# Attention pass: the mapped q is split in two by POOL, numerator and denominator become three-pass products, and DVE maps q first in its step

## The chip, the cores and the metric

One core of a Trainium2 chip runs the whole program. The metric is the device time of one execution in microseconds, the median of several runs. The engines are named as the profile names them: PE is TensorE (the matmuls; PEld are its weight loads), DVE is VectorE, ACT is ScalarE, POOL is GpSimd, and SP issues the large DMAs.

## The reference

The program computes two "metaformer" layers over x, of shape (4, 128, 256, 256), four images with 128 channels. The change touches only the first half of the first layer, a linear attention:

```python
q = einsum('oc,bchw->bohw', q_w, layer_norm_over_channels(x)) + q_b
Q = elu(q) + 1                                     # per head of 16 channels
KV, ksum = K^T V / S, K.sum(axis=tokens)           # from a subsampled x, small
Z = 1 / (Q . ksum + 1e-6)
out = (Q . KV) * Z * S
x = x + proj_w @ out + proj_b
```

For each image KV and ksum are spread out to two 128x128 matrices that are zero outside the heads' blocks. The numerator Q . KV and the denominator Q . ksum are then each one 128x128 product over all tokens. The same pass also layer-norms the new x, multiplies it by the next layer's W, and collects batch statistics of the result. What follows (a recurrence over tokens, spectral gating, a mixture of experts) is not touched.

## The kernel before

The stage is `attention_pass`. All tokens of the four images are cut into 512 tiles of 512 tokens; a tile is 128 partitions (channels) by 512 columns. Eight tiles make one load of x from HBM (2 MB, two buffers), 16 tiles make a turn, and there are 32 turns; an image has 8 turns. The loop is written by hand for each engine: step k of an engine does the work of tile k - lag for several lags, in the order in which its `step` function lists them, and the engines meet only through semaphores. `locate(r, k, lag, TILES)` gives the tile of a lag; `wait` is a semaphore wait that is left out where its value is not positive. So the order in each engine's `step` is the order of its queue.

A tile t goes through the engines so (lags in brackets):

- DVE copies x to fp32r, x_high [0, line 82 through `high_part`]; POOL subtracts, x_low = x - x_high [0, line 401]. The matmul operands in fp32r are half of the number each: the high part is rounded, the low part is the rest. `split_product` (line 85) then builds a product from three passes: w_high times low, w_high times high, w_low times high. Where w_low is None (the centering matrix is exact in fp32r) there are two.
- PE centers x into pc [1], ACT squares it [1], PE averages the squares into pvar [3], ACT takes Ln and Exp for rstd [3]. PE makes q in pq in three passes [3].
- DVE scales, qs = pq * rstd [4, line 529]. ACT makes exp(qs + b) in qe and relu(qs + b) in qs [4, lines 485 and 486]. DVE maps, qe = min(qe, 1) + qs, which is elu + 1 [5, line 534].
- PE multiplies the mapped q by the two matrices of the image, both in f32: pden = kvd[:, C:2C] with qe (line 457) and pnum = kvd[:, 0:C] with qe (line 459) [5]. In f32 a product of 512 columns shows as two matmul instructions. Before them it waits for kvd (`kvd_ready`, once per turn), for the map (`q_mapped`) and for ACT to have read the last pden.
- ACT makes 1/den from pden by Ln and Exp in att [6, lines 473 and 475], DVE multiplies by pnum [6, line 540], PE projects into ppr [7, line 420], DVE adds bias and x into x1 [7, line 549].
- DVE rounds x1 to x1_high [8, line 82 again, shown under the name ap_x_high], POOL subtracts for x1_low [8, line 389, shown as ap_x_low], PE centers [9], ACT squares, PE averages and multiplies by W in three passes into pw [11], ACT makes rstd1 [11], DVE scales into wx and takes batch statistics [12, lines 563 and 567].

PE's order within a step is pc, ppr, pvar, pvar1, pc of x1, pq, pw, pden, pnum. ACT's is Ln and Exp of the denominator, square, Exp and Relu of q, Ln and Exp of rstd, square of x1, Ln and Exp of rstd1. DVE's is x_high, qs, the map, att, x1, x1_high, wx, statistics. POOL's is x1_low, then at the first tile of a turn the copy of kvd (line 396), then x_low. The copy of kvd waits for `num_ready` of all tiles of the turn before, since the products read the buffer that it overwrites.

SP loads x into one of two halves of a turn's buffer as soon as DVE has written the last x1 of the eight tiles that the half held, and stores x1 and wx.

pc, pvar, pq, pden, pnum, ppr, pvar1 and pw are one PSUM tensor of 512 columns each. qs, qe, att, rstd have two slots each, x_high and x_low four.

Of the kernel before, what the change touches and what calls it, by code (L numbers as in the profile page):

```python
# [15 lines left out]
F32R = mybir.dt.float32r  # L16
# [6 lines left out]
TILE = 512  # L23
# [290 lines left out]
def attention_pass(nc, d, g):  # L314
# [4 lines left out]
    with Scope(nc, "ap") as s:  # L319
# [9 lines left out]
        kvd = s.sb("kvd", [128, 2 * C])  # L329
        pc, pvar, pq, pden, pnum, ppr, pvar1, pw = map(s.ps, "pc pvar pq pden pnum ppr pvar1 pw".split())  # L330
# [52 lines left out]
        def _(pool):  # L383
            def step(r, k):
                if at := locate(r, k, 8, TILES):
                    turn, slot, t = at
                    pool.wait_ge(high1_ready, t + 1)
                    wait(pool, w_ready, t - 3)
                    nc.gpsimd.tensor_tensor(by_windows(x1_low, slot), tile_of(x1, slot), by_windows(x1_high, slot),  # L389
                                            ALU.subtract).then_inc(low1_ready, 1)  # L390
                at = locate(r, k, 4, TILES)
                if at and at[1] == 0:
                    turn, slot, t = at

                    wait(pool, num_ready, turn * PERIOD)
                    nc.gpsimd.tensor_copy(kvd[:], g["kvden"][:, bass.ds(turn // (PAIRS // B) * (2 * C), 2 * C)]).then_inc(kvd_ready, 1)
# [9 lines left out]
        def _(pe):  # L406
            def step(r, k):
# [43 lines left out]
                if at := locate(r, k, 5, TILES):  # L451
                    turn, slot, t = at
                    if slot == 0:
                        pe.wait_ge(kvd_ready, turn + 1)
                    pe.wait_ge(q_mapped, t + 1)
                    wait(pe, lnd_ready, t)
                    mm(pden[:], kvd[:, C:2 * C], qe[:, slot % 2], start=True, stop=True).then_inc(den_ready, 1)
                    wait(pe, att_ready, t)
                    mm(pnum[:], kvd[:, 0:C], qe[:, slot % 2], start=True, stop=True).then_inc(num_ready, 1)
# [54 lines left out]
        def _(dve):  # L514
            v = nc.vector

            def step(r, k):
                if at := locate(r, k, 0, TILES):
# [11 lines left out]
                if at := locate(r, k, 5, TILES):  # L530

                    turn, slot, t = at
                    dve.wait_ge(q_exped, t + 1)
                    v.scalar_tensor_tensor(qe[:, slot % 2], qe[:, slot % 2], 1.0, qs[:, slot % 2], ALU.min, ALU.add
                                           ).then_inc(q_mapped, 1)
# [1310 lines left out]
```

## Time and profile before

| what | us |
|---|---|
| median of 3 runs | 9851.64 (9835.8 to 9852.14) |
| the profiled execution | 9846.15 |
| its span, first to last instruction | 9844.5 |
| attention pass, first to last x_high or x1_high cast | 328.2 to 3825.6 |
| busy over the whole span: PE, DVE, ACT, POOL | 8387.2, 7020.7, 6195.9, 4439.9 |
| mean granted TensorE clock | 0.919 |

The span is what the hardware profiler saw from the first to the last instruction. An engine's busy time is the sum of its instructions; ends of matmuls are modelled, so that a pipelined stream of them shows overlapping instructions, and their starts are the better measure. In the order of time a row gives the start, the length, the engine and the line of the source, the output and its inputs with their shapes, and in brackets how long the engine was idle before the instruction and whose work ended that. An instruction that starts early and waits inside (for a port, or for its operands) is shown as long, not as idle time.

### The profile page before, as it was taken

The page shows a single profiled execution, that of the slowest core. Times are in us where ns is not written, and L with a number is a line of the kernel's source. Part 1 is how long each engine was busy: PE and PEld are TensorE (multiplying, and loading weights), DVE is VectorE, ACT ScalarE, POOL GpSimd, SP SyncE. Part 2 cuts the span into 40 slices and gives each one's busy share as a digit, 9 for nine tenths or more (in the row PEclk, how much of TensorE's full clock was granted, in tenths as well). Part 3 has the DMA queues.
Part 4 walks back from the last instruction along what each step waited for, and adds up shares of the span by engine and source line. Part 5 has one row for each costly group of instructions (what it writes and reads, how often), then busy time and mean ns, then how long its engine had stood idle before and what let it go on. Part 6 is the DMA issues. An engine that isn't in the chain of part 4 may idle for free. (4 is left out here: it accounts for less than half of the span.)

```text
span 9844.5 us, 126260 instructions
## 1 busy us (share of the span) xinstructions
PE 8387.2 (85%) x29618; PEld 4862.4 (49%) x29618; DVE 7020.7 (71%) x12239; ACT 6195.9 (63%) x10583; POOL 4439.9 (45%) x3542
## 2 busy tenths in 40 slices
PE   6899999999999998898889698897899999985500
PEld 3455555555555554444444387787533333335400
DVE  2687788778878887898999666466698999982100
ACT  2698898888888887888888511111377777760000
POOL 0233333333333332777777432023377677751144
PEclk8999999999999999999999899999999999995555
DMA  3366666666666666566666401100488888873355
GB/s 123 84 121 111 119 111 119 111 119 111 120 111 119 111 119 171 242 275 267 252 260 275 175 10 61 70 34 37 146 251 235 248 252 249 243 223 107 39 2 2
DMA packets 1474717, 1436.34 MB, mean 146 GB/s; under 512 B 278370, under 2 KB 1394978, under 8 KB 1444962
## 3 DMA queue, kind: packets, MB, share of 16 engines
q1 hardware_dynamic: 1346466, 1431.67, 54.7%
q10 hardware_dynamic: 110592, 0.44, 1.5%
q0 software_dynamic: 17408, 1.35, 0.3%
q8 instruction: 102, 1.67, 0.1%
q14 instruction: 149, 1.21, 0.0%
HBM read 692.40 MB, written 740.32 MB: 146 GB/s over the span
## 5 line engine op out<-in xcount | busy, mean ns | idle before, releaser
L389 POOL TENSOR_TENSOR ap_x_low<-ap_x,ap_x_high 128x512 fp32r<-128x512 f32 x512 | 664.2, 1297 | 2084.9 <-DVE ap_x_high L82 2084.9
L1457 POOL TENSOR_TENSOR es_x<-es_rr,es_up 128x512 f32<-128x512 f32 x512 | 733.3, 1432 | 433.7 <-DVE es_up L1398 433.7
L82 DVE CAST ap_x_high<-ap_x 128x512 fp32r<-128x512 f32 x1024 | 763.4, 746 | 220.2 <-PE ap_pq L90 130.4
L90 PE MATMUL ap_pc<-ap_x_low,g_cen_high 128*128 128x512 f32 x1024 | 803.8, 785 | 79.6 <-POOL ap_x_low L401 78.0
L959 POOL TENSOR_TENSOR rn_xr<-rn_xr,rn_xn 128x512 f32<-128x512 f32 x512 | 649.4, 1272 | 419.7 <-DVE rn_xn L870 419.7
L401 POOL TENSOR_TENSOR ap_x_low<-ap_x,ap_x_high 128x512 fp32r<-128x512 f32 x512 | 660.2, 1290 | 337.7 <-DVE ap_x_high L82 337.7
L1466 POOL TENSOR_SCALAR es_v<-es_vv 128x260 f32<-128x260 f32 x512 | 579.4, 1132 | 221.3 <-DVE es_vv L1408 216.0
L753 PE MATMUL rn_pv<-rn_wy,g_VT 128*128 128x256 f32 x2160 | 549.6, 417 | 132.5 <-DVE rn_xn L870 115.3
L954 POOL TENSOR_TENSOR rn_xr<-rn_xr,rn_wy 128x2048 f32<-128x2048 f32 x128 | 580.6, 4574 | 97.5 <-ACT rn_wy L909 97.5
L1324 PE MATMUL es_pc<-es_x,g_cen 128*128 128x512 f32 x1024 | 577.8, 646 | 31.9 <-POOL es_x L1457 31.9
L1244 POOL TENSOR_TENSOR sg_yb<-sg_work 128x256 f32<-128x256 f32 (+1 forms) x136 | 142.7, 1049 | 992.4 <-DVE sg_work L1212 992.4
L1340 PE MATMUL es_pg<-es_x,g_qcWcGc 128*64 128x512 f32 x1024 | 550.3, 619 | 27.9 <-DVE es_lg L1418 27.8
L1398 DVE SCALAR_TENSOR_TENSOR es_up<-es_vv,es_v 128x256 f32<-128x256 f32 x1024 | 549.6, 577 | 21.4 <-issue 12.5
L809 DVE SCALAR_TENSOR_TENSOR rn_pv<-rn_wy,g_bnss,rn_pv 128x256 f32<-128x256 f32 x1088 | 494.0, 489 | 98.9 <-PE rn_pv L753 77.9
L774 PE MATMUL rn_pvar<-rn_sq,g_ones 128*128 128x512 f32 x1024 | 524.4, 599 | 42.1 <-ACT rn_sq L926 42.1
L1329 PE MATMUL es_pvar<-es_sq,g_ones 128*128 128x512 f32 x1024 | 528.9, 598 | 36.8 <-ACT es_sq L1365 36.7
L1535 POOL DMA_DIRECT2D out_dram<-ea_new x512 | 275.6, 538 | 630.3 <-DVE ea_new L1723 329.0
L909 ACT ACTIVATE rn_wy<-rn_pv,g_bnss 128x256 f32<-128x256 f32 x1088 | 491.7, 482 | 95.9 <-DVE rn_pv L809 93.9
L549 DVE SCALAR_TENSOR_TENSOR ap_x<-ap_ppr,g_cols,ap_x 128x256 f32<-128x256 f32 x1024 | 448.9, 481 | 142.3 <-PE ap_ppr L420 101.3
L540 DVE TENSOR_TENSOR ap_att<-ap_pnum,ap_att 128x512 f32<-128x512 f32 x512 | 354.1, 692 | 273.2 <-ACT ap_att L475 272.2
L425 PE MATMUL ap_pvar<-ap_sq,g_ones 128*128 128x512 f32 x1024 | 541.0, 611 | 0.4 <-ACT ap_rstd L491 0.4
L420 PE MATMUL ap_ppr<-ap_att,g_projT 128*128 128x512 f32 x1024 | 537.6, 607 | 0.0
(234 smaller groups left out, 22455.5 us busy)
## 6 DMA issues: line engine op xcount, KB each, us to landing
rn_wy<-s_wxs SPq DMA_DIRECT2D x34, 4096.0 KB, 15.9
ap_x<-in_x SPq DMA_DIRECT2D x64, 2048.0 KB, 9.1
s_x1s<-ap_x SPq DMA_DIRECT2D x64, 2048.0 KB, 21.8
s_wxs<-ap_wx SPq DMA_DIRECT2D x64, 2048.0 KB
rn_xr<-s_x1s SPq DMA_DIRECT2D x32, 4096.0 KB, 12.2
s_rs<-rn_xr SPq DMA_DIRECT2D x32, 4096.0 KB, 11.3
es_rr<-s_rs SPq DMA_DIRECT2D x64, 2048.0 KB, 19.4
out_dram<-es_x SPq DMA_DIRECT2D x64, 2048.0 KB, 13.9
```

The lines of the kernel that those rows point to most:

```text
L82: return eng.tensor_copy(out, x)
L90: m = nc.tensor.matmul(out, w, x, start=(i == 0), stop=(i == len(parts) - 1))
L389: nc.gpsimd.tensor_tensor(by_windows(x1_low, slot), tile_of(x1, slot), by_windows(x1_high, slot), ALU.subtract).then_inc(low1_ready, 1)
L401: nc.gpsimd.tensor_tensor(x_low[:, slot % 4], x_line(slot), x_high[:, slot % 4], ALU.subtract).then_inc(low_ready, 1)
L753: mm(pv[i], g["VT"][:], rhs, start=True, stop=True).then_inc(product_ready[i], 1)
L954: t(xr[:, half, c], xr[:, half, c], wy[:, half, c], ALU.add).then_inc(x2_ready, 1)
L959: t(flat(xr, half)[:, c], flat(xr, half)[:, c], xn[:, u % 4], ALU.add).then_inc(r_ready, 1)
L1324: mm(pc[slot % 2][:], g["cen"][:], line(x3, slot), start=True, stop=True).then_inc(centered, 1)
L1340: mm(pg[slot % 2][rows, :], g["qcWcGc"][:, 2 * C:2 * C + EXPERTS], line(x3, slot), start=True, stop=True).then_inc(gate_ready, 1)
L1398: m = v.scalar_tensor_tensor(up[:, slot % 2, :, :, odd], vv[:, slot % 2, :, 1:n + 1], 0.75, v25[:, slot % 2, :, 2 * odd:2 * odd + n], ALU. ...
L1457: nc.gpsimd.tensor_tensor(line(x3, slot).rearrange("p (j w i) -> p j w i", w=WINDOWS, i=WIN), rr[:, half, :, slot % SUP].rearrange("p w (i ...
L1466: nc.gpsimd.tensor_scalar(v25[:, slot % 2], vv[:, slot % 2], 0.25, None, ALU.mult).then_inc(v25_ready, 1)
```

## The change

POOL gets a new piece of work, first in its step: once DVE has mapped q (lag 5), it rounds qe to fp32r (`qm_high`) and subtracts (`qm_low`), each with two slots. pden and pnum are then built by `split_product` from the two parts of q and the two parts of kvd, three passes each, and PE waits for `mapped_low` rather than `q_mapped`. At the first tile of a turn POOL, after its copy of kvd, also rounds it (`kvd_high`) and subtracts (`kvd_low`); `kvd_ready` is given by the last of the three. `wait_alone` is a wait followed by an instruction that only raises an otherwise unused semaphore (`passed`), so that the wait stands by itself in the queue. On DVE the map of q moves from third to first in the step, ahead of the cast that makes x_high and its waits.

```diff
--- before.py
+++ after.py
@@ -327,6 +327,10 @@
         x_high, x_low, x1_high, x1_low = map(four, "x_high x_low x1_high x1_low".split())
         high_ready, low_ready, high1_ready, low1_ready = s.sems("high_ready low_ready high1_ready low1_ready")
         kvd = s.sb("kvd", [128, 2 * C])
+        kvd_high, kvd_low = (s.sb(nm, [128, 2 * C], F32R) for nm in ("kvd_high", "kvd_low"))
+        qm_high, qm_low = (s.sb(nm, [128, 2, TILE], F32R) for nm in ("qm_high", "qm_low"))
+        kvd_in, kvd_rounded, mapped_high, mapped_low, passed = s.sems(
+            "kvd_in kvd_rounded mapped_high mapped_low passed")
         pc, pvar, pq, pden, pnum, ppr, pvar1, pw = map(s.ps, "pc pvar pq pden pnum ppr pvar1 pw".split())
         centered, squared, var_ready, ln_ready, rstd_ready = s.sems("centered squared var_ready ln_ready rstd_ready")
         q_ready, q_scaled, q_exped, q_mapped, kvd_ready = s.sems("q_ready q_scaled q_exped q_mapped kvd_ready")
@@ -382,6 +386,14 @@
         @block.gpsimd
         def _(pool):
             def step(r, k):
+                if at := locate(r, k, 5, TILES):
+                    turn, slot, t = at
+                    wait(pool, num_ready, t - 1)
+                    wait_alone(pool, q_mapped, t + 1, passed)
+                    high_part(nc.gpsimd, qm_high[:, slot % 2], qe[:, slot % 2]).then_inc(mapped_high, 1)
+                    pool.wait_ge(mapped_high, t + 1)
+                    nc.gpsimd.tensor_tensor(qm_low[:, slot % 2], qe[:, slot % 2], qm_high[:, slot % 2], ALU.subtract
+                                            ).then_inc(mapped_low, 1)
                 if at := locate(r, k, 8, TILES):
                     turn, slot, t = at
                     pool.wait_ge(high1_ready, t + 1)
@@ -393,7 +405,11 @@
                     turn, slot, t = at
 
                     wait(pool, num_ready, turn * PERIOD)
-                    nc.gpsimd.tensor_copy(kvd[:], g["kvden"][:, bass.ds(turn // (PAIRS // B) * (2 * C), 2 * C)]).then_inc(kvd_ready, 1)
+                    nc.gpsimd.tensor_copy(kvd[:], g["kvden"][:, bass.ds(turn // (PAIRS // B) * (2 * C), 2 * C)]).then_inc(kvd_in, 1)
+                    wait_alone(pool, kvd_in, turn + 1, passed)
+                    high_part(nc.gpsimd, kvd_high[:], kvd[:]).then_inc(kvd_rounded, 1)
+                    pool.wait_ge(kvd_rounded, turn + 1)
+                    nc.gpsimd.tensor_tensor(kvd_low[:], kvd[:], kvd_high[:], ALU.subtract).then_inc(kvd_ready, 1)
                 if at := locate(r, k, 0, TILES):
                     turn, slot, t = at
                     pool.wait_ge(high_ready, t + 1)
@@ -452,11 +468,13 @@
                     turn, slot, t = at
                     if slot == 0:
                         pe.wait_ge(kvd_ready, turn + 1)
-                    pe.wait_ge(q_mapped, t + 1)
+                    pe.wait_ge(mapped_low, t + 1)
                     wait(pe, lnd_ready, t)
-                    mm(pden[:], kvd[:, C:2 * C], qe[:, slot % 2], start=True, stop=True).then_inc(den_ready, 1)
+                    split_product(nc, pden[:], kvd_high[:, C:2 * C], kvd_low[:, C:2 * C], qm_high[:, slot % 2],
+                                  qm_low[:, slot % 2]).then_inc(den_ready, 1)
                     wait(pe, att_ready, t)
-                    mm(pnum[:], kvd[:, 0:C], qe[:, slot % 2], start=True, stop=True).then_inc(num_ready, 1)
+                    split_product(nc, pnum[:], kvd_high[:, 0:C], kvd_low[:, 0:C], qm_high[:, slot % 2],
+                                  qm_low[:, slot % 2]).then_inc(num_ready, 1)
             run_steps(pe, TILES, 12, step)
 
         @block.scalar
@@ -515,6 +533,12 @@
             v = nc.vector
 
             def step(r, k):
+                if at := locate(r, k, 5, TILES):
+
+                    turn, slot, t = at
+                    dve.wait_ge(q_exped, t + 1)
+                    v.scalar_tensor_tensor(qe[:, slot % 2], qe[:, slot % 2], 1.0, qs[:, slot % 2], ALU.min, ALU.add
+                                           ).then_inc(q_mapped, 1)
                 if at := locate(r, k, 0, TILES):
                     turn, slot, t = at
                     if slot % SUP == 0:
@@ -527,12 +551,6 @@
                     dve.wait_ge(q_ready, t + 1)
                     wait(dve, q_mapped, t - 1)
                     v.tensor_tensor(qs[:, slot % 2], pq[:], rstd[:, slot % 2], ALU.mult).then_inc(q_scaled, 1)
-                if at := locate(r, k, 5, TILES):
-
-                    turn, slot, t = at
-                    dve.wait_ge(q_exped, t + 1)
-                    v.scalar_tensor_tensor(qe[:, slot % 2], qe[:, slot % 2], 1.0, qs[:, slot % 2], ALU.min, ALU.add
-                                           ).then_inc(q_mapped, 1)
                 if at := locate(r, k, 6, TILES):
                     turn, slot, t = at
                     dve.wait_ge(z_ready, t + 1)
```

## Rows read from the trace of the kernel before

**Rows 1.** Windows: stretch, length, then busy us (instructions) of each engine, clock, DMA.
```profile
core 0: us, PE busy (x) PEld busy (x) DVE busy (x) ACT busy (x) POOL busy (x), PEclk, DMA share, GB/s
300.00:3850.00 3550.00, 3444.68 (x10304) 1954.22 (x10304) 2825.89 (x4634) 3127.05 (x5127) 1315.37 (x1056) 0.98 0.64 114
```
**Rows 2.** Order of time, TensorE: start us, length us, engine, line, output and inputs.
```profile
2009.44 0.40 PE L90 MATMUL ap_pq<-ap_x_low,g_qcWc_high 128*128 128x512 f32 x1
...
2010.13 0.39 PE L90 MATMUL ap_pw<-ap_x_low,g_qcWc_high 128*128 128x512 f32 x1
...
2010.83 1.02 PE L457 MATMUL ap_pden<-ap_qe,ap_kvd 128*128 128x512 f32 x2
...
2011.68 1.02 PE L459 MATMUL ap_pnum<-ap_qe,ap_kvd 128*128 128x512 f32 x2
...
2017.43 1.02 PE L457 MATMUL ap_pden<-ap_qe,ap_kvd 128*128 128x512 f32 x2
```
**Rows 3.** Order of time, ScalarE; in brackets the idle time before.
```profile
2011.88 0.69 ACT L473 ACTIVATE ap_att<-ap_pden,g_eps 128x512 f32<-128x512 f32 x1 [0.41 <-PE ap_pden L457]
...
2013.70 0.71 ACT L485 ACTIVATE ap_qe<-ap_qs,g_cols 128x512 f32<-128x512 f32 x1
```
**Rows 4.** Order of time, VectorE and GpSimd, the same step.
```profile
2010.01 1.29 POOL L401 TENSOR_TENSOR ap_x_low<-ap_x,ap_x_high 128x512 fp32r<-128x512 f32 x1
...
2010.33 1.25 DVE L82 CAST ap_x_high<-ap_x 128x512 fp32r<-128x512 f32 x1 [0.22 <-PE ap_pq L90]
...
2011.51 0.68 DVE L529 TENSOR_TENSOR ap_qs<-ap_pq,ap_rstd 128x512 f32<-128x512 f32 x1
...
2012.11 0.68 DVE L534 SCALAR_TENSOR_TENSOR ap_qe<-ap_qe,ap_qs 128x512 f32<-128x512 f32 x1
...
2013.27 0.69 DVE L540 TENSOR_TENSOR ap_att<-ap_pnum,ap_att 128x512 f32<-128x512 f32 x1 [0.48 <-ACT ap_att L475]
...
2014.07 0.88 DVE L549 SCALAR_TENSOR_TENSOR ap_x<-ap_ppr,g_cols,ap_x 128x256 f32<-128x256 f32 x2
...
2014.86 0.42 DVE L82 CAST ap_x_high<-ap_x 128x512 fp32r<-128x512 f32 x1
...
2015.36 1.29 POOL L389 TENSOR_TENSOR ap_x_low<-ap_x,ap_x_high 128x512 fp32r<-128x512 f32 x1 [4.05 <-DVE ap_x_high L82]
...
2016.02 0.69 DVE L567 BATCH_NORM_STATS2 g_bn<-ap_wx 128x512 f32 x1
...
2016.60 1.29 POOL L401 TENSOR_TENSOR ap_x_low<-ap_x,ap_x_high 128x512 fp32r<-128x512 f32 x1
```
**Rows 5.** Order of time at the turn's boundary, where kvd is copied.
```profile
2071.08 1.02 PE L459 MATMUL ap_pnum<-ap_qe,ap_kvd 128*128 128x512 f32 x2
...
2072.32 0.40 POOL L396 COPY ap_kvd<-g_kvden 128x256 f32 x1 [2.88 <-PE ap_pnum L459]
...
2072.67 1.26 POOL L401 TENSOR_TENSOR ap_x_low<-ap_x,ap_x_high 128x512 fp32r<-128x512 f32 x1
...
2074.18 0.47 PE L90 MATMUL ap_pc<-ap_x_low,g_cen_high 128*128 128x512 f32 x1 [2.07 <-POOL ap_x_low L401]
```
**Rows 6.** Window behind the boundary, and line 396: ns min/median/max, first and last start.
```profile
2076.00:2077.00 1.00, 1.00 (x3) 0.48 (x2) 0.90 (x3) 0.73 (x2) 0.00 (x0) 0.50 0.00 0
...
L396 POOL COPY ap_kvd<-g_kvden x32: 394/396/401, 334.1 to 3711.1; 128x256 f32 x30, 128x256 f32<-128x256 f32 x2
```
**Rows 7.** Order of time in the upsampling stage: VectorE and GpSimd side by side.
```profile
8007.93 1.28 POOL L1457 TENSOR_TENSOR es_x<-es_rr,es_up 128x512 f32<-128x512 f32 x1 [0.29 <-DVE es_up L1398]
8007.93 1.56 DVE L1408 SCALAR_TENSOR_TENSOR es_vv<-es_y 128x260 f32<-128x260 f32 x1
...
8010.85 0.43 DVE L1408 SCALAR_TENSOR_TENSOR es_vv<-es_y 128x260 f32<-128x260 f32 x1
8010.94 1.47 POOL L1457 TENSOR_TENSOR es_x<-es_rr,es_up 128x512 f32<-128x512 f32 x1 [0.38 <-DVE es_up L1398]
```
**Rows 8.** The page: a group (count, busy us, mean ns, idle before), and DMA issues.
```profile
L954 POOL TENSOR_TENSOR rn_xr<-rn_xr,rn_wy 128x2048 f32<-128x2048 f32 x128 | 580.6, 4574 | 97.5 <-ACT rn_wy L909 97.5
...
ap_x<-in_x SPq DMA_DIRECT2D x64, 2048.0 KB, 9.1
```

## The prediction

> **What bounds the kernel now.** I read the stage first, in the view of windows: the attention pass fills the span from about 330 to 3830 us, and it is the only stage whose code changes. Over 300 to 3850 us PE is busy 3445 of 3550 us, ACT 3127, DVE 2826, POOL 1315 [rows 1]. PE's busy time alone says little, since matmul ends are modelled, so I went to the order of time of one step and read starts. The f32 products pden and pnum, two instructions each, start 0.85 us apart; a three-pass product holds PE for 0.69 us (pq's first pass to pw's first) or 0.70 (pw's to pden); and pden starts again 6.60 us later [rows 2]. ACT waits 0.41 us in each step for pden [rows 3], so its own work takes 6.60 - 0.41 = 6.19. DVE waits 0.22 for pq and 0.48 for ACT, POOL is idle for half of the step [rows 4]. So PE's own stream sets 6.60 us per tile, and ACT is next at 6.19.
>
> Once in 16 tiles there is something else: POOL copies kvd when the last pnum of the turn is done, and x_low of the tile that PE needs next stands behind that copy in POOL's queue. pnum starts at 2071.08, the copy at 2072.32, x_low at 2072.67, and PE resumes at 2074.18 after 2.07 us idle [rows 5]. Behind that pause the granted clock falls from 1.00 to 0.50 (1.2 GHz) [rows 6], so PE pays again. The 32 copies run from 334.1 to 3711.1 us [rows 6], which is 3377 / 31 = 108.9 us per turn; 16 x 6.60 is 105.6, so a turn's break costs 3.3 us on average.
>
> **The change part by part.**
> *Two products in three passes.* Two f32 products of 0.85 become two of 0.69 to 0.70 [rows 2]: 0.15 to 0.16 us each; I take 0.16, 0.32 per step; PE's step becomes 6.28, ACT's 6.19 still fits under it. Over 512 tiles: 512 x 0.32 = 164 us less, if PE stays the bound.
>
> *POOL's split of q.* Two more POOL instructions per step. The subtraction has the form of x_low, 1.29 us [rows 4]. The rounding copy of 512 columns isn't in the trace. Nearest row: POOL's plain f32 copy of 256 columns, 0.396 us [rows 6]; twice that, 0.79, is an upper end for the same work per column. The far end is the two-input form with a rounded output, 1.29 [rows 4]. I take 0.75, near the copy, since it reads one tensor as the copy does. POOL then has 3 x 1.29 + 0.75 = 4.6 of 6.28 us. Beside the product: pden's new wait (mapped_low) is late only if the split is late; qe is ready about 4 us before pden starts today (map 2012.11 + 0.68, pden 2017.43 [rows 2, 4]). Behind pden on PE stand pnum and the next pc, so a late split would stop all; with a split of 2.1 us plus signals it isn't late.
>
> *The Trainium skill bears on that copy's price (GPSIMD Engine Reference, Engine selection): operations with one input run on POOL at roughly line rate, those with two about half as fast as on DVE. The trace has the two-input form at 1.29 us beside the 256-column copy at 0.396 [rows 4, 6], which fits it; the sum above doesn't use it.*
>
> *DVE maps q first.* It adds no DVE work, but moves it in time. Put att (2013.27) at zero [rows 4]: x1 +0.80, the x1_high cast +1.59, x1_low on POOL +2.09, x_low +3.33 to +4.62, bn_stats +2.75. DVE's next instruction can start about 0.60 after bn (the pitch of qs to qe), at +3.35, beside x_low. Today that one waits for pq and is the x_high cast, which takes 1.25 instead of 0.42 because POOL's x_low runs: it ends 0.28 after it [rows 4]. Now it will be qe. In the upsampling stage a DVE operation with two SBUF inputs started with a POOL operation takes 1.56, and 0.43 when it starts 0.09 ahead, and then POOL's takes 1.47 instead of 1.28 [rows 7]: first come holds the port. So qe (0.68, of which some 0.55 after release, by 0.28 for 260 columns) ends at +5.17, the cast starts at +5.09 and takes 0.42 as POOL's rounding is only released by qe's end, qs starts at +5.42 and the next att could be at +6.02. PE's 6.28 leaves 0.26 there. ACT takes qs at 0.43 after att (2013.70 against 2013.27 [rows 3, 4]), and qs now ends at +6.10, 0.6 before the next step's use. POOL: rounding from +5.51, subtraction +6.36 to +7.65, which is 1.37 after the next att; the x1_high cast comes at +1.59. It fits with 0.2 to spare. The edit itself is costed at nothing; its cover is that 0.26 and 0.2, and without it the step grows by whatever exceeds them.
>
> *SP's queue.* The load of x is issued when x1 is stored and lands in 9.1 us [rows 8]. The cast two steps later now starts 0.47 after x_low's end rather than beside it, at 9.4 us from x1's end, so the load is about as hidden as before; at most 0.1 of wait.
>
> *kvd at the turn.* Copy, rounding and subtraction now stand before x_low in the break, each waiting for the one before. Today x_low starts 0.35 after the copy [rows 5]. After: copy 0.40, a signal to itself (0.08 to 0.14, by the 0.08 from cast end to x1_low's start [rows 4]), rounding 0.40, signal, subtraction of 256 columns. Its price: 2048 columns take 4.57, 512 take 1.29 [rows 4, 8], 2.14 ns per column, so 0.75; upper end 1.29. Sum 1.75 against 0.35: 1.4 us more of idle PE (to 1.9). The half clock after it lasts as long as before, or somewhat longer with the longer pause: 0.2 (0 to 0.9). 32 x 1.6 = 51 us more.
>
> **Sum.** 164 - 51 = 113 us less. The profiled execution took 9846.15 us with a span of 9844.5; the median of the runs is 9851.64, 5 us above. 9851.6 - 113 = 9739. A turn would take 108.9 - 5.1 + 1.6 = 105.4 us. Bounds for this case: kvd 1.3 without a clock loss gives 122 us less, 9730; kvd 1.9 with 0.9 of clock 90 us, so 74 less, and 10 off for 0.15 per product, up to 9788.
>
> **The rivals.**
> 1. *POOL's rounding takes the port before the x_high cast: slower.* qe's end releases POOL's rounding about 0.08 later, while the cast stands 0.08 before it in DVE's queue. If POOL nevertheless gets in first, the cast waits from +5.09 to about +6.00, ends at +6.27, qs starts at +6.19 and the next att at +6.79. A step of 6.79 is above 6.60: (16 x 0.19 + 1.6) x 32 = 149 us more, 10000. It decides as soon as DVE's order is held for over 0.26 us, and turns the sign over about 0.48 (a step of 6.50). For it: two holds per step where there was one, and a row in which both started together and POOL won [rows 7]. Against: the row in which DVE was 0.09 ahead and won [rows 7].
> The Trainium skill speaks for it: GpSimd instructions and DVE's two-port modes block each other (Advanced Engine Details and Errata, VectorE Performance Modes), and operations with two SBUF inputs are in it too (GPSIMD Engine Reference, Key points). The trace agrees on both, 1.25 against 0.42 for the cast and 1.56 against 0.43.
> 2. *The rounding costs like a two-input operation, 1.29.* Then the loop POOL's x_low, qe 0.55, signal 0.08, cast 0.26, rounding, signal 0.1, subtraction 1.29, x1_high cast 0.27, signal 0.08, x1_low 1.24, x_low 1.29 is 5.16 + 1.29 = 6.45 per step. (16 x 0.15 - 1.9) x 32 = 16 us less: 9836, no change that counts. It matters from 1.12 us on.
> 3. *qe gets the port ahead of x_low.* They come within 0.02 us of each other (+3.35 and +3.33). Then x_low ends 0.55 later, with the cast behind qe 0.82. PE needs x_low 0.25 before pc [rows 5]; today it is 0.99 early (x_low ends 2017.89, pc is due at 2019.13), and 0.52 with the shorter step. It would be late by 0.03 to 0.30, over a loop of two steps: 6.29 to 6.43 per step. At 6.43: (16 x 0.17 - 1.6) x 32 = 36 us less, 9815.
> 4. *The change doesn't do what it says*, for one that pden and pnum run no faster than in f32: pq and pw in the same operand forms say otherwise. Only the kvd loss would be left, 9903.
>
> **How the numbers follow.** Forecast (PE-bound at 6.28): 0.56, its own range 9725 to 9788. Rival 3: 0.16, 9740 to 9815. Rival 2: 0.10. Rival 1: 0.15. Rival 4 and others: 0.03. The likeliest gives 9740. The range from 9722 to 9840 leaves out rivals 1 and 4 and a little on the low side. Faster by over 0.2% (20 us; about what a measurement here can tell from no change): forecast and rival 3, 0.72, and a share of rival 2, 0.74; within 0.2%: 0.09; slower: 0.17.
>
> **What would show it.** In the changed kernel's order of time: pden to pnum 0.70 apart, pden to pden 6.28; POOL's rounding at 0.8 or below; qe at about 1.3, held by x_low, and the x_high cast at 0.42 behind it; ACT's wait for pden about 0.1. At a turn, three POOL instructions on kvd and PE's wait for x_low about 3.5 us; starts of the kvd copies 105.4 us apart. It is wrong if a step is longer than 6.28: then the row whose wait ends last tells which rival it is, the x_high cast above 1 us (1), POOL's rounding above 1.1 us (2), or pc waiting for x_low in each step (3).

## The result, and the profile after

| what | before | after |
|---|---|---|
| median, us | 9844.4 (4 runs, 9835.8 to 9852.14) | 9725.36 (4 runs, 9718.43 to 9728.42) |
| profiled execution, its span | 9846.15, 9844.5 | 9724.27, 9722.6 |
| last x_high or x1_high cast of the pass | 3825.6 | 3693.5 |
| a turn (spread of 32 kvd copies / 31) | 108.94 | 104.78 |

The time falls by 119 us, a ratio of 0.9878 [0.9861, 0.9895]; the forecast was 113 us less, 9740. In the profiled executions the pass ends 132 us earlier and the span is 122 us shorter; the other 10 us are lost in later stages, which the change does not touch.

Busy time, first the page's row for the whole span, then the window that covers the pass (columns as in [rows 1]):

```profile
PE 8214.9 (84%) x30642; PEld 5046.1 (52%) x30642; DVE 7083.5 (73%) x12239; ACT 6130.2 (63%) x10583; POOL 5620.8 (58%) x4630
...
300.00:3850.00 3550.00, 3366.28 (x11662) 2190.88 (x11662) 2986.28 (x4830) 3149.59 (x5313) 2532.95 (x2165) 0.98 0.66 122
```

POOL's 1315 us in this window have become 2533, and the stage is shorter all the same: POOL had the time, and PE did not. How much PE gained is read from starts, in the order of time of the changed kernel, TensorE:

```profile
2043.85 0.39 PE L90 MATMUL ap_pden<-ap_qm_low,ap_kvd_high 128*128 128x512 f32 x1
...
2048.71 0.39 PE L90 MATMUL ap_pq<-ap_x_low,g_qcWc_high 128*128 128x512 f32 x1
...
2049.39 0.39 PE L90 MATMUL ap_pw<-ap_x_low,g_qcWc_high 128*128 128x512 f32 x1
...
2050.07 0.39 PE L90 MATMUL ap_pden<-ap_qm_low,ap_kvd_high 128*128 128x512 f32 x1
...
2050.75 0.39 PE L90 MATMUL ap_pnum<-ap_qm_low,ap_kvd_high 128*128 128x512 f32 x1
...
2051.43 0.39 PE L90 MATMUL ap_pc<-ap_x_low,g_cen_high 128*128 128x512 f32 x1
```

All four products now follow each other at 0.68 us; before, pq and pw took 0.69 and 0.70, the f32 products 0.85 each [rows 2]. From pden to pden is 6.22 us in these rows (6.227 is the median of all steps) where it was 6.60. ScalarE's wait for pden is half of the 0.41 of [rows 3], in the same view:

```profile
2050.95 0.69 ACT L491 ACTIVATE ap_att<-ap_pden,g_eps 128x512 f32<-128x512 f32 x1 [0.20 <-PE ap_pden L90]
```

DVE and POOL through one step, the rows that answer to [rows 4]:

```profile
2043.04 1.29 POOL L417 TENSOR_TENSOR ap_x_low<-ap_x,ap_x_high 128x512 fp32r<-128x512 f32 x1
2043.07 1.82 DVE L540 SCALAR_TENSOR_TENSOR ap_qe<-ap_qe,ap_qs 128x512 f32<-128x512 f32 x1
...
2044.81 0.41 DVE L82 CAST ap_x_high<-ap_x 128x512 fp32r<-128x512 f32 x1
2045.04 0.65 POOL L82 CAST ap_qm_high<-ap_qe 128x512 fp32r<-128x512 f32 x1 [0.71 <-issue]
2045.14 0.68 DVE L553 TENSOR_TENSOR ap_qs<-ap_pq,ap_rstd 128x512 f32<-128x512 f32 x1
...
2045.77 1.28 POOL L395 TENSOR_TENSOR ap_qm_low<-ap_qe,ap_qm_high 128x512 fp32r<-128x512 f32 x1
...
2046.12 0.69 DVE L558 TENSOR_TENSOR ap_att<-ap_pnum,ap_att 128x512 f32<-128x512 f32 x1 [0.29 <-ACT ap_att L493]
```

POOL is 0.03 us ahead, and the map of q takes 1.82 us instead of 0.68: it ends 0.56 after x_low. The cast behind it runs free at 0.41, the rounding starts beside it and takes 0.65, the subtraction 1.28. DVE still waits 0.29 for ACT before att, so its longer way costs nothing here.

This is one of two patterns. Of the 443 maps of q from 500 to 3400 us x_low held 203, as above. Another 212 were free, at about 0.68 us; then x_low took 1.74 to 1.85 us, and in most of these steps the cast behind the map had to wait for it:

```profile
1456.20 0.68 DVE L540 SCALAR_TENSOR_TENSOR ap_qe<-ap_qe,ap_qs 128x512 f32<-128x512 f32 x1
1456.24 1.79 POOL L417 TENSOR_TENSOR ap_x_low<-ap_x,ap_x_high 128x512 fp32r<-128x512 f32 x1
...
1456.79 1.52 DVE L82 CAST ap_x_high<-ap_x 128x512 fp32r<-128x512 f32 x1
```

The median step is 6.23 us beside a held map and 6.24 beside a free one.

The boundary of a turn, answering to [rows 5], all in the order of time:

```profile
2008.91 0.40 POOL L408 COPY ap_kvd<-g_kvden 128x256 f32 x1 [2.51 <-PE ap_pnum L90]
2009.48 0.40 POOL L82 CAST ap_kvd_high<-ap_kvd 128x256 fp32r<-128x256 f32 x1 [0.17 <-POOL ap_kvd L408]
2009.96 0.72 POOL L412 TENSOR_TENSOR ap_kvd_low<-ap_kvd,ap_kvd_high 128x256 fp32r<-128x256 f32 x1
2010.64 1.26 POOL L417 TENSOR_TENSOR ap_x_low<-ap_x,ap_x_high 128x512 fp32r<-128x512 f32 x1
...
2012.14 0.47 PE L90 MATMUL ap_pc<-ap_x_low,g_cen_high 128*128 128x512 f32 x1 [3.44 <-POOL ap_x_low L417]
```

x_low starts 1.73 us after the copy (0.35 before), and PE is idle for 3.44 us (2.07 before). Windows in the idle time and behind it (the columns of [rows 1]; the third number from the end is the clock):

```profile
2011.00:2012.00 1.00, 0.00 (x0) 0.00 (x0) 0.00 (x0) 0.00 (x0) 1.00 (x2) 1.00 1.19 134
...
2013.00:2014.00 1.00, 1.00 (x3) 0.47 (x2) 0.25 (x1) 1.00 (x3) 0.81 (x1) 0.80 0.10 16
2014.00:2015.00 1.00, 1.00 (x2) 0.34 (x1) 1.00 (x4) 0.70 (x2) 0.00 (x0) 0.50 0.00 0
...
2017.00:2018.00 1.00, 1.00 (x6) 0.82 (x5) 1.00 (x1) 0.37 (x1) 0.54 (x1) 1.00 0.00 0
```

PE is idle at a clock of 1.00, works at 0.50 from about 2013.6 (0.80 is the mean of that microsecond) and has 1.00 again from 2017.

Two views of the whole stage sum this up: the copies of kvd (ns min/median/max, first and last start), and TensorE's waits (sum in us, times, longest) from 500 to 3700 us:

```profile
L408 POOL COPY ap_kvd<-g_kvden x32: 395/397/398, 333.8 to 3582.0; 128x256 f32 x30, 128x256 f32<-128x256 f32 x2
```
```profile
PE ap_pc L90 <- POOL ap_x_low L417: 103.3, 30, 3.5
```

(3582.0 - 333.8) / 31 = 104.78 us per turn. This mean holds a first turn that is short while the pipeline fills (100.52 us; 102.94 in the kernel before), so the break is better read from the starts of pden, as the time across a boundary less the usual steps in it: 5.0 us on average over the 31 boundaries, where it was 3.5. The 3.3 that the prediction gives for the kernel before comes from the mean, and is low for that reason.

The break has two sizes. Behind 23 of the 31 pauses, in either kernel, the granted clock falls to 0.50, and the break is 5.5 us (4.0 before). Behind the other 8 it stays at 1.00, and the break is 3.7 us (2.3 before). Two windows of the changed kernel, each 10 us from the end of a pause of 3.44 us:

```profile
2012.10:2022.10 10.00, 9.96 (x28) 5.95 (x29) 6.62 (x10) 7.31 (x13) 6.10 (x6) 0.83 0.10 16
...
2117.50:2127.50 10.00, 9.99 (x33) 6.29 (x34) 7.82 (x14) 8.92 (x15) 6.95 (x7) 1.00 0.14 19
```

PE's one wait of weight is that of the 30 boundaries in this stretch, 3.44 us each.

### The profile page after: what moved, and what is told of

Read it like the earlier page. It is cut to its first block and busy times, and to the rows that moved or that the text cites. A ratio compares the mean times of both kernels' runs of the same rounds, so it can differ in the third digit from the quotient of the medians.

```text
span 9722.6 us, 129975 instructions
## 1 busy us (share of the span) xinstructions
PE 8214.9 (84%) x30642; PEld 5046.1 (52%) x30642; DVE 7083.5 (73%) x12239; ACT 6130.2 (63%) x10583; POOL 5620.8 (58%) x4630
## 5 line engine op out<-in xcount | busy, mean ns | idle before, releaser
L401 POOL TENSOR_TENSOR ap_x_low<-ap_x,ap_x_high 128x512 fp32r<-128x512 f32 x512 | 666.5, 1302 | 585.7 <-DVE ap_x_high L82 585.7
L417 POOL TENSOR_TENSOR ap_x_low<-ap_x,ap_x_high 128x512 fp32r<-128x512 f32 x512 | 788.2, 1540 | 330.7 <-DVE ap_x_high L82 330.7
L90 PE MATMUL ap_pc<-ap_x_low,g_cen_high 128*128 128x512 f32 x1024 | 618.8, 604 | 124.7 <-POOL ap_x_low L417 123.0
L82 DVE CAST ap_x_high<-ap_x 128x512 fp32r<-128x512 f32 x1024 | 652.3, 637 | 76.6 <-DMA ap_x<-in_x 66.3
L395 POOL TENSOR_TENSOR ap_qm_low<-ap_qe,ap_qm_high 128x512 fp32r<-128x512 f32 x512 | 655.3, 1280 | 41.0
L540 DVE SCALAR_TENSOR_TENSOR ap_qe<-ap_qe,ap_qs 128x512 f32<-128x512 f32 x512 | 599.6, 1171 | 4.1 <-ACT ap_qs L504 4.1
L771 PEld LDWEIGHTS rn_pv<-rn_wy,g_VT 128*128 128x128 f32 x2160 | 381.1, 207 | 314.5 <-issue 130.8
```

The costliest lines, as they stand in the source:

```text
L82: return eng.tensor_copy(out, x)
L90: m = nc.tensor.matmul(out, w, x, start=(i == 0), stop=(i == len(parts) - 1))
L395: nc.gpsimd.tensor_tensor(qm_low[:, slot % 2], qe[:, slot % 2], qm_high[:, slot % 2], ALU.subtract).then_inc(mapped_low, 1)
L417: nc.gpsimd.tensor_tensor(x_low[:, slot % 4], x_line(slot), x_high[:, slot % 4], ALU.subtract).then_inc(low_ready, 1)
L771: mm(pv[i], g["VT"][:], rhs, start=True, stop=True).then_inc(product_ready[i], 1)
```

## The experiments

The time of the unchanged kernel differs a little from one set of runs to the next (9844 us in the result, 9776 to 9784 here), so each ratio, and each difference to the kernel before, is against its runs beside that experiment; a turn is the mean from the kvd copies as above. My theory (A): the step gains what the two products gain, the split of q is hidden, and the kvd chain in front of x_low takes some of it back. The rivals are those of the prediction. In the expectations A is this theory, or the step of it that the run puts to the test, and B what would have to hold in its place. The changed kernel itself was run again as the yardstick.

> The changed kernel itself once more, as the base for the runs beside it. It took 119 us less than the kernel before; the kernel without the q split, on another chip, took 126 us less with the same 104.8 us per turn. Every theory: 0.986 to 0.990 of the kernel before, 104.8 us between starts of the kvd copies.

Measured: 9659.97 us, ratio 0.9875 [0.9858, 0.9891], 120 us less; 104.91 us per turn.

**The map of q back in its old place, third.**

```diff
@@ DVE, step
-                if at := locate(r, k, 5, TILES):
-                    turn, slot, t = at
-                    dve.wait_ge(q_exped, t + 1)
-                    v.scalar_tensor_tensor(qe[:, slot % 2], qe[:, slot % 2], 1.0, qs[:, slot % 2], ALU.min, ALU.add
-                                           ).then_inc(q_mapped, 1)
...
                     v.tensor_tensor(qs[:, slot % 2], pq[:], rstd[:, slot % 2], ALU.mult).then_inc(q_scaled, 1)
+                if at := locate(r, k, 5, TILES):
+                    turn, slot, t = at
+                    dve.wait_ge(q_exped, t + 1)
+                    v.scalar_tensor_tensor(qe[:, slot % 2], qe[:, slot % 2], 1.0, qs[:, slot % 2], ALU.min, ALU.add
+                                           ).then_inc(q_mapped, 1)
```

> The changed kernel with DVE's map of q back in its old place, behind the x_high cast and qs. Theory A (the new place carries the gain): the map now starts 0.8 us after POOL's x_low ends and ends at 1.5, POOL's rounding runs 1.6 to 2.2, its subtraction 2.3 to 3.6, and that holds the x1_high cast, which arrives at 3.0, until 3.85; x1_low and x_low end 2.6 us later, so a step takes about 6.45 us instead of 6.22: 16 x 32 x 0.23 = 118 us more than the changed kernel's 9725, about 9843, and the x1_high cast is seen at about 1.2 us rather than 0.42. Theory B (PE stays the bound whatever DVE's order is): 6.22 per step, 9725 within 15 us.

Measured: 9746.07 us, ratio 0.9960 [0.9946, 0.9974], 38 us less than before, where the map first brought 120; 107.76 us per turn, 2.85 more than the 104.91 with the map first (91 us over 32 turns). That is A, below its 118 us. Order of time (line 401 is x1_low here):

```profile
2086.57 0.69 ACT L491 ACTIVATE ap_att<-ap_pden,g_eps 128x512 f32<-128x512 f32 x1 [0.48 <-PE ap_pden L90]
...
2089.17 1.28 POOL L395 TENSOR_TENSOR ap_qm_low<-ap_qe,ap_qm_high 128x512 fp32r<-128x512 f32 x1
...
2089.63 1.10 DVE L82 CAST ap_x_high<-ap_x 128x512 fp32r<-128x512 f32 x1
...
2090.81 1.30 POOL L401 TENSOR_TENSOR ap_x_low<-ap_x,ap_x_high 128x512 fp32r<-128x512 f32 x1 [0.36 <-DVE ap_x_high L82]
...
2093.08 0.69 ACT L491 ACTIVATE ap_att<-ap_pden,g_eps 128x512 f32<-128x512 f32 x1 [0.48 <-PE ap_pden L90]
```

With the old order POOL's subtraction lies across a cast of DVE, which takes 1.10 us instead of 0.42, and POOL then waits for that cast. Such steps take 6.51 us; others in the same run take 6.23. So the order is worth most of the gain, 82 of 120 us, once the split is there.

**The order alone, in the kernel before.**

```diff
@@ DVE, step (of the kernel before)
+                if at := locate(r, k, 5, TILES):
+                    turn, slot, t = at
+                    dve.wait_ge(q_exped, t + 1)
+                    v.scalar_tensor_tensor(qe[:, slot % 2], qe[:, slot % 2], 1.0, qs[:, slot % 2], ALU.min, ALU.add
+                                           ).then_inc(q_mapped, 1)
                 if at := locate(r, k, 0, TILES):
...
-                if at := locate(r, k, 5, TILES):
-                    turn, slot, t = at
-                    dve.wait_ge(q_exped, t + 1)
-                    v.scalar_tensor_tensor(qe[:, slot % 2], qe[:, slot % 2], 1.0, qs[:, slot % 2], ALU.min, ALU.add
-                                           ).then_inc(q_mapped, 1)
```

> The kernel before with DVE's map of q first in its step, nothing else of the change. Theory A (PE bounds the kernel before, DVE's order is free): 6.60 per step, 108.9 us per turn, the time of the kernel before within 10 us; qe now takes 1.2 us or more beside POOL's x_low, and the x_high cast 0.42. Theory B (the order alone brings or costs something): more than 20 us either way.

Measured: 9776.69 us, ratio 1.0001 [0.9992, 1.0011]; 108.97 us per turn. The map now takes 1283 ns on average (view by lines, 500 to 3500 us: us in total, mean ns, idle before), and nothing follows from it, as PE still sets 6.60:

```profile
L522 DVE SCALAR_TENSOR_TENSOR ap_qe<-ap_qe,ap_qs 128x512 f32<-128x512 f32 x440 | 564.5, 1283 | 0.0
```

**The products, with the split done for the first two tiles only.**

```diff
+                    if isinstance(t, int) and t < 2:
                         wait(pool, num_ready, t - 1)
...
-                    pe.wait_ge(mapped_low, t + 1)
+                    if isinstance(t, int) and t < 2:
+                        pe.wait_ge(mapped_low, t + 1)
+                    pe.wait_ge(q_mapped, t + 1)
```

> The changed kernel without POOL's split of q behind the first two tiles: the three-pass products read the two parts of the first two tiles over and over, so numerator and denominator are wrong from tile 2 on. PE's, DVE's and ACT's instructions stay, PE waits for the map itself. Theory A (the split is hidden beside PE): the step stays at 6.22 us, 9725 within 15 us. Theory B (the split costs something through the port it shares with DVE): the step is shorter than 6.22; if POOL's holds of DVE were all of what keeps the step above ACT's own 6.15, at most 0.07 x 512 = 36 us less, 9690.

Measured: 9657.84 us, ratio 0.9875 [0.9859, 0.9892]; 104.78 us per turn, the same as with the split. The 0.65 + 1.28 us that POOL spends per tile are covered, as far as the two intervals can tell.

**The split and the kvd chain, but products in f32.**

```diff
-                    split_product(nc, pden[:], kvd_high[:, C:2 * C], kvd_low[:, C:2 * C], qm_high[:, slot % 2],
-                                  qm_low[:, slot % 2]).then_inc(den_ready, 1)
+                    mm(pden[:], kvd[:, C:2 * C], qe[:, slot % 2], start=True, stop=True).then_inc(den_ready, 1)
...
-                    split_product(nc, pnum[:], kvd_high[:, 0:C], kvd_low[:, 0:C], qm_high[:, slot % 2],
-                                  qm_low[:, slot % 2]).then_inc(num_ready, 1)
+                    mm(pnum[:], kvd[:, 0:C], qe[:, slot % 2], start=True, stop=True).then_inc(num_ready, 1)
```

> The changed kernel with pden and pnum as f32 products again, everything else as changed: POOL still splits q and kvd, PE still waits for the split. Theory A (the passes are all of the gain, and the kvd chain is a loss of 1.6 to 1.9 us per turn): a step takes 6.60 us and a turn's break 5 us, so 9844 + 32 x 1.6 to 1.9 = 9895 to 9905. Theory B (the gain is in DVE's new order): 9725 or little above. Theory C (the split costs PE more than it shows today): above 9920.

Measured: 9812.7 us, ratio 1.0029 [1.0016, 1.0041], 29 us more than before. Steps are 6.60 again, and the copies and PE's wait (500 to 3600 us) are

```profile
L408 POOL COPY ap_kvd<-g_kvden x32: 392/396/396, 333.4 to 3742.7; 128x256 f32 x30, 128x256 f32<-128x256 f32 x2
```
```profile
PE ap_pc L90 <- POOL ap_x_low L417: 96.2, 28, 3.5
```

The gain is the products' own, which settles rival 4. The loss by the kvd chain is there, but smaller than its idle time says: 109.98 - 108.94 = 1.04 us per turn, though PE is idle for 3.44 instead of 2.07 us at each boundary. The granted clock accounts for the rest: it falls behind 16 of the 31 pauses in this kernel and behind 23 in the kernel before. The break is 5.3 us with that fall and 3.7 without it; summed over the 31 boundaries that is 30 us more than before.

**The kvd work out of x_low's way.** In the changed kernel the block moves behind the split of q, one step later:

```diff
@@ POOL, step: the kvd block now stands between the split of q and x1_low
-                at = locate(r, k, 4, TILES)
+                at = locate(r, k, 5, TILES)
```

> The changed kernel with POOL's work on kvd one step later in its queue, behind the split of the turn's first tile, so that x_low of the tile that PE needs next is no longer behind it. Theory A (a turn's break of 5.2 us is PE's wait for x_low behind kvd, and the half clock that follows that wait): both go, a turn takes 16 x 6.22 = 99.6 to 100 us, 5.2 x 32 = 166 us less than 9725, about 9560, and no row of the granted clock at 0.50 in the stage. Theory B (the wait moves to pden, which needs kvd, or to x_low of the next step): 0.5 to 1.5 us per turn are left, 9575 to 9610, and the clock may still fall. Theory C (the clock falls once per turn for another reason): 1.7 us per turn are left, 9615.

Measured: 9527.02 us, ratio 0.9737 [0.9720, 0.9753], 257 us less than before and so 137 less than the changed kernel (120), short of A's 166; 100.57 us per turn. The waits of 3.4 us are gone, and the granted clock is 1.00 from 400 to 3450 us, so A's cause holds. What is left is B's: x_low still comes late once per turn (waits, 500 to 3700 us), by at most 0.6:

```profile
PE ap_pc L90 <- POOL ap_x_low L417: 15.2, 31, 0.6
```

Order of time at such a place: the map of q had the port first, x_low took 1.75 us, and PE waited.

```profile
2053.91 1.75 POOL L417 TENSOR_TENSOR ap_x_low<-ap_x,ap_x_high 128x512 fp32r<-128x512 f32 x1
...
2055.91 0.47 PE L90 MATMUL ap_pc<-ap_x_low,g_cen_high 128*128 128x512 f32 x1 [0.35 <-POOL ap_x_low L417]
```

**The same in the kernel before:** its kvd copy moves behind x_low.

```diff
@@ POOL, step (of the kernel before): this block now stands last
                 at = locate(r, k, 4, TILES)
                 if at and at[1] == 0:
                     turn, slot, t = at
                     wait(pool, num_ready, turn * PERIOD)
                     nc.gpsimd.tensor_copy(kvd[:], g["kvden"][:, bass.ds(turn // (PAIRS // B) * (2 * C), 2 * C)]).then_inc(kvd_ready, 1)
```

> The kernel before with POOL's copy of kvd moved behind x_low in its step, nothing else. Theory A (the break of 3.3 us per turn is PE's wait for x_low behind that copy, with the half clock behind it): a turn takes 16 x 6.60 = 105.6 us, 3.3 x 32 = 107 us less than the kernel before. What the change itself is worth without the break is then the difference to the run with kvd behind the split and x_low first, 99.4 against 105.6 us per turn: 32 x 6.2 = 198 us. Theory B (the clock falls or PE pauses once per turn for another reason): at least 1.3 us per turn are left, at most 65 us less.

Measured: 9663.15 us, ratio 0.9884 [0.9868, 0.9901], 113 us less; 105.33 us per turn, and 105.60 in nearly every turn behind the first, which is 16 steps of 6.60 with no break left. Moving one copy of 0.40 us brings nearly as much as the whole change.

**The rounding as a two-input operation** (rival 2).

```diff
-                    high_part(nc.gpsimd, qm_high[:, slot % 2], qe[:, slot % 2]).then_inc(mapped_high, 1)
+                    nc.gpsimd.tensor_tensor(qm_high[:, slot % 2], qe[:, slot % 2], zero[:], ALU.add
+                                            ).then_inc(mapped_high, 1)
```

> The changed kernel with POOL's rounding of q written as a two-input operation (qe plus a tile of zeros, rounded), the same values. This is the second rival of the prediction made real: the rounding takes 1.28 us in place of 0.72. By the loop of the prediction (x_low, qe, cast, rounding, subtraction, the held x1_high cast, x1_low, x_low) the step becomes 5.16 + 1.28 = 6.44 against 6.22: 16 x 0.22 = 3.5 us more per turn, about 108, and 0.22 x 512 = 113 us more than the changed kernel. Theory B (POOL has more room than that loop says, since qe gets the port ahead of x_low in part of the steps): under 40 us more.

Measured: 9692.28 us, ratio 0.9908 [0.9891, 0.9924], 32 us more than the changed kernel; 105.91 us per turn. Lines, 500 to 3500 us:

```profile
L397 POOL TENSOR_TENSOR ap_qm_high<-ap_qe,ap_zero 128x512 fp32r<-128x512 f32 x453 | 637.4, 1407 | 91.4 <-issue 84.9 <-DVE ap_qe L545 6.6
```

The rounding costs 1.41 us, twice that of the copy form, and the loop of rival 2 still does not close: it would have given 113 us, not 32. In the same view the map's mean is 995 ns and x_low's 1634, so x_low held the map in fewer steps than in the changed kernel (121 of 438 against 203 of 443, 500 to 3400 us); that this is what shortens the loop is argued, not shown.

**Who is first, the cast or the rounding?** (rival 1) Two edits; in the first the cast waits for the signal that also releases the rounding, in the second for the rounding's end:

```diff
@@ first kernel, DVE
                     wait(dve, q_ready, t - 3)
+                    wait(dve, q_mapped, t - 4)
                     high_part(v, x_high[:, slot % 4], x_line(slot)).then_inc(high_ready, 1)
@@ second kernel, DVE
                     wait(dve, q_ready, t - 3)
+                    wait(dve, mapped_high, t - 4)
                     high_part(v, x_high[:, slot % 4], x_line(slot)).then_inc(high_ready, 1)
```

> The changed kernel with one more wait on DVE: the x_high cast waits for qe's own signal, so that it and POOL's rounding are let go by the same event rather than the cast 0.16 us earlier. This is the first rival of the prediction made real. Theory A (whoever comes first holds the port for its whole instruction, and POOL wins a tie): the cast is seen at 1 us or more behind the rounding, DVE's order is held for 0.66 us more, a step takes about 6.02 + 0.66 = 6.68, 0.46 x 512 = 233 us more than the changed kernel, slower than before. Theory B (DVE wins the tie, or a one-input operation of POOL doesn't hold the port): only the signal's 0.2 us, 6.22 to 6.25 per step, up to 15 us more.

> The changed kernel with the x_high cast waiting for the end of POOL's rounding of q, the state that the first rival of the prediction describes (in the run with a wait for qe's signal the cast still came 0.06 us ahead of the rounding). DVE is held from 0.08 before qe's end to 0.82 behind it, 0.9 us. Theory A (the loop of the first rival: DVE has 0.3 us to spare in a step of 6.22, the rest lengthens it): 6.22 - 0.30 + 0.90 = 6.8 per step, 0.6 x 512 = 300 us more than the changed kernel, slower than the kernel before by some 180; the cast meets the subtraction, and if it loses to that too, 8 us per step. Theory B (DVE's order has more room, since qe is held less when it comes late): under 150 us more.

Measured, the first: 9659.26 us, ratio 0.9877 [0.9861, 0.9894]; 104.84 us per turn, no loss. Order of time:

```profile
2059.83 0.43 DVE L82 CAST ap_x_high<-ap_x 128x512 fp32r<-128x512 f32 x1
2059.89 0.84 POOL L82 CAST ap_qm_high<-ap_qe 128x512 fp32r<-128x512 f32 x1 [0.70 <-issue]
```

The cast is still first, by 0.06 us, and the rounding waits. This run does not bring about rival 1, so it says only that one signal's length is not enough for it. The second: 10343.35 us, ratio 1.0578 [1.0560, 1.0596], 567 us more; 126.57 us per turn. Order of time:

```profile
2037.87 1.81 DVE L540 SCALAR_TENSOR_TENSOR ap_qe<-ap_qe,ap_qs 128x512 f32<-128x512 f32 x1
...
2040.53 1.27 POOL L395 TENSOR_TENSOR ap_qm_low<-ap_qe,ap_qm_high 128x512 fp32r<-128x512 f32 x1
2040.56 1.53 DVE L82 CAST ap_x_high<-ap_x 128x512 fp32r<-128x512 f32 x1 [0.87 <-POOL ap_qm_high L82]
...
2045.74 1.80 DVE L540 SCALAR_TENSOR_TENSOR ap_qe<-ap_qe,ap_qs 128x512 f32<-128x512 f32 x1
```

The cast waits 0.87 us for the rounding and then loses to the subtraction too, which is 0.03 us ahead: 1.53 us. From map to map is 7.87 us. So the place where rival 1 was put is the dangerous one; a cast that lost to the rounding alone was not produced.

**x_low ahead of x1_low in POOL's queue,** on top of the moved kvd block:

```diff
@@ POOL, step: x_low's block, with no edit in it, now stands before that of x1_low
```

> The changed kernel with kvd behind the split as in the run before, and x_low ahead of x1_low in POOL's queue. The run before took 100.57 us per turn where 16 x 6.22 is 99.6: in part of its steps qe had the port first, x_low took 1.78 and PE waited for it (0.35 us in one step). Theory A (that is the rest): x_low now runs while POOL would wait for x1_high, qe meets no POOL instruction, qe is seen at 0.68 and x_low at 1.29, a turn takes 99.6 us, 31 us less than the run before. Theory B (the hold moves to the x1_high cast, which now meets x_low): the cast is seen at 0.6 to 1.2 us, and with DVE's spare 0.3 us per step a turn still takes 99.6 to 100.5, 0 to 31 us less. Theory C: slower than the run before, as x1_low becomes late for PE.

Measured: 9491.7 us, ratio 0.9705 [0.9689, 0.9721], 288 us less than before and 168 less than the changed kernel beside it. Lines, 500 to 3500 us, and the copies:

```profile
L411 POOL TENSOR_TENSOR ap_x_low<-ap_x,ap_x_high 128x512 fp32r<-128x512 f32 x480 | 619.1, 1290 | 23.2 <-DVE ap_x_high L82 23.2
...
L540 DVE SCALAR_TENSOR_TENSOR ap_qe<-ap_qe,ap_qs 128x512 f32<-128x512 f32 x481 | 352.1, 732 | 0.0
```
```profile
L402 POOL COPY ap_kvd<-g_kvden x32: 393/397/405, 341.6 to 3422.3; 128x256 f32 x30, 128x256 f32<-128x256 f32 x2
```

x_low and the map no longer meet at the port (1290 and 732 ns, against 1340 median and 1201 mean in the changed kernel), TensorE has no wait left in that stretch, and a turn takes 99.38 us; nearly every turn behind the first takes 99.62 to 99.69, 16 steps of 6.227. This is the best of the kernels here. Against the kernel before with its copy moved, the break gone in both, it is 105.60 - 99.64 = 5.96 us per turn ahead, 0.37 per step. That is the products' gain measured a second way, 191 us over 32 turns; the medians differ by 175 (288 - 113).

## Why the prediction was right, and where not

- **Two products in three passes: right, under-sized.** The term was 0.16 us per product, 0.32 per step, 164 us. A product took 0.68, so the two gave 2 x 0.17, and pq and pw, which I left as they were, gave 0.03 more. The step fell by 0.373, which is 191 us, 27 more than the term. The Trainium skill (FP8 and Floating Point Precision, TensorE Precision Notes) says that a full f32 product makes four passes. An estimate by that page: three passes would take 3/4 of 0.85, 0.64 us; the measured 0.68 is a little above, and it decides.
- **ScalarE behind it: more room than was read.** Its own work was taken as 6.19 us and its wait for pden forecast at 0.1. The wait is 0.20, so its own work fits in 6.02.
- **The split: right.** Rounding 0.65 (mean 0.72 in the step's group; I took 0.75), subtraction 1.28, all of it hidden, as the run without the split shows.
- **The map first: the edit's own price was right; the pattern held in about half of the steps, and its part in the gain was not told.** In 203 of 443 steps the map was held for 1.82 us, ended 0.56 behind x_low (0.55 predicted), and the cast took 0.41; DVE's remaining slack was 0.29. The sign that I gave, a map of about 1.3 us, does not fit my own working, in which it runs from +3.35 to +5.17. In 212 steps the map had the port instead. That this second pattern costs so little was not foreseen. The prediction costed the edit at nothing, which holds for the edit alone (ratio 1.0001); it did not say that the products' gain depends on it. With the split and the old order, 82 us of the 120 are lost.
- **kvd at the turn: right, slightly over-sized.** 1.73 us from copy to x_low (1.75 predicted), PE's idle time 3.44 (3.5). The break grew by 1.47 us on average, from 3.55 to 5.01, not by 1.6: 45 us over the 31 boundaries instead of 51. The guess in it was the half clock behind the longer pause. Where the clock falls it costs 1.7 to 1.8 us in both kernels, and it falls equally often, so the longer pause adds next to nothing there. The prediction's 3.3 and 4.9 us for a break are both low, as the mean turn holds the short first one.
- **The sum.** In the stage: 27 us more from the products and 6 less for kvd than predicted; against that, two steps in each turn are 0.1 longer (7 us in all), and some 7 us go at the pass's start and end, neither of which was in the sum. So the stage gains 132 us instead of 113. About 10 us of that did not reach the span of this execution, and the medians differ by 119. The close agreement of the total is thus partly luck: terms that were off against each other.
- **Rival 1** did not come about: in the rows shown the cast was ahead of the rounding. **Rival 2's** premise failed (0.65 us), and its loop was too long by the run with 1.41 us. **Rival 3** did occur, in the 212 steps of the second pattern, where it was given a chance of 0.16. Its price was overstated: 6.24 us per step against 6.29 to 6.43, and in the changed kernel PE has no wait for x_low outside the boundaries. Without the boundary's break it does cost, 100.57 against 99.38 us per turn, and the pause at the boundary may have hidden it before; that last part is argued, not shown. **Rival 4** fell with the f32 run.

A rule of the Trainium skill bears on the port (SBUF — State Buffer, SBUF: two separate sides): between a GpSimd instruction and a DVE one that is in a two-port mode or has two SBUF inputs, whoever starts first has the shared pair for the whole instruction. Most rows agree: 0.41 to 0.43 us for a cast that started first, 1.53 for one that came 0.03 later than the subtraction. By the rows' starts alone it does not always come out, as the last section shows, and there the measurement decides.

## What to carry to other kernels

Work moved to an engine with time to spare is free only if the order of that engine and of its port neighbour is set for it: here the new order alone brought nothing and the split in the old order 38 of 120 us, while the order of blocks in POOL's queue brought 168 us more, with no instruction taken away. Read the rare boundary as carefully as the step: a copy of 0.40 us ahead of a critical instruction once in 16 tiles cost 113 us in the kernel before. Sum the step and the boundary apart, as two terms that agree only in their total tell little. And a mean over all turns holds the first one, which is short: read the step and the break from turns in the middle.

## What was not expected of the hardware

- The clock does not fall in the pause. In the idle microsecond 2011 to 2012 the granted clock is 1.00, and it is 0.50 (1.2 GHz) only from about 2013.6 on, when PE has been back at work since 2012.14. It does not fall behind every pause: behind 23 of 31 in the kernel before and in the changed one, behind 16 of 31 in the one with f32 products, with the same 3.44 us of idle time as in the changed kernel. A fall cost about 1.7 us in each of them. What decides whether it comes is not shown.
- The contest at the shared port is settled by hundredths of a microsecond: 0.06 ahead is enough for DVE's cast (0.43 us, POOL's rounding 0.84), 0.03 ahead for POOL (x_low 1.29, the map 1.82). Below 0.03 the starts do not tell who wins: in 98 of the 212 steps with a free map x_low starts first, by up to 0.027 us, and is yet the one that waits. The loser pays the winner's whole rest.

```profile
1400.03 1.84 POOL L417 TENSOR_TENSOR ap_x_low<-ap_x,ap_x_high 128x512 fp32r<-128x512 f32 x1
...
1400.04 0.68 DVE L540 SCALAR_TENSOR_TENSOR ap_qe<-ap_qe,ap_qs 128x512 f32<-128x512 f32 x1
```

- Twelve passes in a row, four products in one operand form, run at 0.227 us each, while two of these products, pq and pw, took 0.69 and 0.70 ahead of f32 ones.
